# Splitting the normalisation's two-scalar multiply, and moving one window's scores ahead of another's transposes

## Chip, cores, metric

The kernel runs on the eight cores of one Trainium2 chip, each with 1024 of the 8192 tokens. The metric is the time on the device, in microseconds, of the slowest core. The cores do not exchange data.

## The reference

One transformer layer with a sliding-window attention and a quantised feed-forward network beside each other, both on the same layer-normalised input:

```
xn  = layernorm(x)                       # x: 8192 x 4096, f32
Q   = xn @ Wq.T   (32 heads of 128);  K = xn @ Wk.T;  V = xn @ Wv.T   (one head, shared)
Qr, Kr = rope(Q), rope(K)
for each window i of 512 tokens, starting every 256:
    a    = sigmoid(Qr[i:i+512] @ Kr[i:i+512].T / sqrt(128))
    a    = a / sum(a, axis=-1)
    wout = a @ V[i:i+512]
    out  = (1 - alpha) * out + alpha * wout    # where two windows overlap
y = x + out @ Wo.T + ffn(xn)             # ffn: silu(xn@Wg) * (xn@Wu) @ Wd, 4-bit weights with scales
```

The row sum divides each row of `a`, and `alpha` (a ramp over 256 tokens) blends the two windows that cover a token. Both are one number per row of `a`.

## The kernel before

Each part of the layer is a block of its own: scales, layer norm, K and V projections (all to 279.5 us), attention (279.5 to 1838.5 us), output projection, gate and up (to about 4760 us), down projection. Only the attention block is touched by the change.

A `Plan` holds for each engine a list of operations with their semaphore waits, and replays it in exactly that order: each engine's queue is in order, and an operation that waits holds everything behind it on that engine. An operation with `fence=True` is followed by a tiny memset (VectorE, line 71) or memzero (ScalarE, line 73) on the same engine, and it is this that raises the semaphore; in the trace, a release by "DVE fb_v L71" or "ACT fb_s L73" is thus a release by the operation before it. `chain(v, ins)` raises a semaphore with the instruction and has VectorE wait for it before its next one.

Attention runs over 32 heads. Five windows cover a core's tokens: windows 0 and 4 have two chunks of 128 queries, windows 1, 2 and 3 four, so 16 chunks a head. A chunk passes through:

- `win_scores` (lines 560 to 603): one matmul of 128 queries against 512 keys (L568) into bank 2 or 3 in turn; on ScalarE the sigmoid (L579), which also gives the row sums in `rs_sb` by a second instruction; on VectorE the normalisation `c_pp`: the reciprocal of the sum (L594), then the chunk in `p_sb` times the reciprocal times the blend weight in `sb_blend` (L596). In window 4 a mask product (L590) and a new row sum (L592) come first. A score matmul waits until the sigmoid two chunks before it is done.
- `win_transposes` (605 to 645): four 128x128 transposes on TensorE (L616) into bank 4 or 5 in turn, and their evacuation into `pt_sb` by ScalarE (L639) for the even chunks and VectorE (L638) for the odd ones. A bank is free again when its evacuation is done.
- `av_block` (647 to 681): 12 matmuls (L659) with V for 512 tokens, then a copy to `at_sb` on VectorE (L676). Block 0 takes windows 0, 1 and 2, block 1 takes 2, 3 and 4.

For the next head, `q_proj` (498) is 32 matmuls of 512 columns for each half of the tokens (L504), and `q_rot_rope` (524) two matmuls (L529) into banks 4 and 5 and six VectorE products and sums (L541, L543, L546). The buffer `p_sb` has two halves, for windows 0, 2, 4 and for windows 1, 3; a sigmoid waits until the transposes of the chunk that had its place are done. `pt_sb` has three slots, for windows 0 and 3, 1 and 4, and 2.

The order is written out by hand in the loop over heads (687 to 708). The weights of a head are loaded by one DMA on the GpSimd queue (L493), a head ahead.

Of the kernel before, what the change touches and what calls it, by code (L numbers as in the profile page):

```python
# [15 lines left out]
ALU = mybir.AluOpType  # L16
# [68 lines left out]
def build_nc():  # L85
# [40 lines left out]
    with st:  # L126
# [4 lines left out]
        sb_blend = E(nc.sbuf_tensor("sb_blend", [128, 20], F32))  # L131
# [9 lines left out]
        def bankbf(i):  # L141
            return pbank[i][:, :].bitcast(BF16)
# [14 lines left out]
        def chain(v, ins):  # L157
            chain_n[0] += 1
            ins.then_inc(s_ch.h, 1)
            v.wait_ge(s_ch.h, chain_n[0])  # L160
# [265 lines left out]
        with contextlib.ExitStack() as st2:  # L426
# [3 lines left out]
            with contextlib.ExitStack() as st2c:  # L430
# [14 lines left out]
                rc_sb = E2c(nc.sbuf_tensor("rc_sb", [128, 8], F32))  # L445
                sv_sb = E2c(nc.sbuf_tensor("sv_sb", [128, 8], F32))
# [43 lines left out]
                def wq_load(h):  # L490
                    par = h % 2
                    pl.op("gpsimd",
                          lambda g, par=par, h=h: g.dma_start(wq[par][:, :],  # L493
                                                              t_wqt[h]),
                          waits=[(s_qpe, 2 * (h - 1))],
                          incs=[(s_wqd[par], 16)])
# [63 lines left out]
                def win_scores(h, w):  # L560
                    nonlocal sg_i
                    par = h % 2
                    nqc = W_NQC[w]
                    for c in range(nqc):
                        bki = 2 + (sg_i % 2)
                        pl.op("tensor",
                              lambda t, w=w, c=c, bki=bki, par=par:
                              t.matmul(pbank[bki][:, :],  # L568
                                       qr_sb[par][:, W_QOFF[w] + c * 128:
                                                  W_QOFF[w] + c * 128 + 128],  # L570
                                       krt[:, 256 * w:256 * w + 512],
                                       start=True, stop=True),
                              waits=[(s_qr, rope_val[h]), (s_sg, sg_i - 1)],
                              incs=[(s_sc, 1)])
                        pw = p_sb[w % 2]
                        rcol = (w % 2) * 4 + c
                        pl.op("scalar",
                              lambda s, c=c, bki=bki, pw=pw, rcol=rcol:
                              s.activation(pw[:, c * 512:(c + 1) * 512],  # L579
                                           pbank[bki][:, :], AF.Sigmoid,  # L580
                                           bias=0.0, scale=SCALE,
                                           accum_out=rs_sb[:, rcol:rcol + 1]),
                              waits=[(s_sc, s_sc.v),
                                     (s_pt, pchunk_free[(w % 2, c)])],
                              incs=[(s_sg, 1)], fence=True)

                        def c_pp(v, w=w, c=c, pw=pw, rcol=rcol):
                            sl = slice(c * 512, (c + 1) * 512)
                            if w == 4:
                                chain(v, v.tensor_mul(  # L590
                                    pw[:, sl], pw[:, sl], sb_w4m[:, :]))
                                chain(v, v.reduce_sum(  # L592
                                    rs_sb[:, rcol:rcol + 1], pw[:, sl], AX.X))
                            chain(v, v.reciprocal(rc_sb[:, rcol:rcol + 1],  # L594
                                                  rs_sb[:, rcol:rcol + 1]))
                            return v.tensor_scalar(  # L596
                                pw[:, sl], pw[:, sl], rc_sb[:, rcol:rcol + 1],
                                sb_blend[:, w * 4 + c:w * 4 + c + 1],
                                ALU.mult, ALU.mult)
                        pl.op("vector", c_pp, waits=[(s_sg, s_sg.v)],  # L600
                              incs=[(s_ps, 1)], fence=True)
                        ps_of_chunk[(h, w, c)] = s_ps.v
                        sg_i += 1

                def win_transposes(h, w):
                    nonlocal pt_i
                    nqc = W_NQC[w]
                    slot = PT_SLOT[w]
                    for c in range(nqc):
                        bki = 4 + (pt_i % 2)  # L610
                        fs, fv = tbank_free[pt_i % 2]

                        def c_tp(t, c=c, bki=bki, pw=p_sb[w % 2]):
                            ins = None
                            for kc in range(4):
                                ins = t.transpose(  # L616
                                    bankbf(bki)[:, kc * 128:(kc + 1) * 128],
                                    pw[:, c * 512 + kc * 128:
                                       c * 512 + kc * 128 + 128],
                                    sb_id[:, :])  # L620
                            return ins
                        tw = [(s_ps, ps_of_chunk[(h, w, c)]), (fs, fv)]
                        if c == 0:
                            tw.append((s_av, slot_free[slot]))
                        pl.op("tensor", c_tp, waits=tw, incs=[(s_pt, 1)])
                        pchunk_free[(w % 2, c)] = s_pt.v

                        eng = "vector" if pt_i % 2 else "scalar"
                        psem = s_pv_v if pt_i % 2 else s_pv_a

                        def c_te(o, c=c, bki=bki, slot=slot, eng=eng):
                            dap = pt_sb[slot][:, :].rearrange(
                                "p (k q) -> p k q", q=512)[
                                :, :, c * 128:c * 128 + 128]
                            sap = bankbf(bki)[:, 0:512].rearrange(
                                "p (k q) -> p k q", q=128)
                            if eng == "vector":
                                return o.tensor_copy(dap, sap)  # L638
                            return o.activation(dap, sap, AF.Copy,  # L639
                                                bias=0.0, scale=1.0)  # L640
                        pl.op(eng, c_te, waits=[(s_pt, s_pt.v)],
                              incs=[(psem, 1)], fence=True)
                        tbank_free[pt_i % 2] = (psem, psem.v)
                        pt_i += 1
                    pv_after_win[(h, w)] = (s_pv_a.v, s_pv_v.v)
# [41 lines left out]
                for h in range(NH):  # L687
                    if h + 1 < NH:
                        wq_load(h + 1)
                    win_scores(h, 0)  # L690
                    if h + 1 < NH:
                        q_proj(h + 1, 0)
                    win_scores(h, 1)
                    win_transposes(h, 0)
                    if h + 1 < NH:
                        q_proj(h + 1, 1)
                    win_scores(h, 2)
                    win_transposes(h, 1)
                    win_transposes(h, 2)
                    av_block(h, 0)  # L700
                    if h + 1 < NH:
                        q_rot_rope(h + 1)
                    win_scores(h, 3)
                    win_scores(h, 4)
                    win_transposes(h, 3)
                    win_transposes(h, 4)
                    av_block(h, 1)
                    sc_after_head[h] = s_sc.v
# [462 lines left out]
```

How the kernel before makes its waits and increments, by code:

```python
        def replay(obj, recs, eng):  # L61
            for waits, emit, incs, fb in recs:
                for h, val in waits:
                    obj.wait_ge(h, val)
                ins = emit(obj)
                if fb is not None:
                    buf, fcnt = fb
                    c = fcnt[0] % 2048
                    fcnt[0] += 1
                    if eng == "vector":
                        ins = obj.memset(buf[0:1, c:c + 1], 0.0)
                    else:
                        ins = obj.memzero(buf[0:1, c:c + 1])
                for h, n in incs:
                    ins.then_inc(h, n)
# [81 lines left out]
        def chain(v, ins):  # L157
            chain_n[0] += 1
            ins.then_inc(s_ch.h, 1)
            v.wait_ge(s_ch.h, chain_n[0])
# [823 lines left out]
                    def f_mm(t, ic=ic, ici=ici, par=par, hs=hs):  # L984
                        ins = None
                        for tc in range(8):
                            if ic == 0 and hs > 0:
                                t.wait_ge(s_fev.h, 8 * (hs - 1) + tc + 1)
                            ins = t.matmul(
                                pbank[tc][:, :],
                                ytl[par][:, ici * TOWN + tc * 128:
                                         ici * TOWN + (tc + 1) * 128],
                                dqb[par][:, ici * 512:(ici + 1) * 512]
                                .bitcast(BF16),
                                start=(ic == 0), stop=(ic == NIC - 1))
                        return ins
```

## Time and profile before

| | us |
|---|---|
| median of 5 runs | 6756.9 |
| lowest, highest of them | 6489.47, 7149.11 |
| the profiled execution | 6501.56 |
| span of its slowest core (core 3) | 6500.0 |
| spans of the eight cores | 6445.4 to 6500.0 |
| TensorE busy in the span | 5296.4 (81%) |
| VectorE busy | 2117.4 (33%) |
| ScalarE busy | 796.5 (12%) |

How to read the rows that follow: PE is TensorE's matmuls, PEld its weight loads, DVE is VectorE, ACT is ScalarE, POOL is GpSimd. A line of the timeline has the start in us, the duration in us, engine, line, operation, output and inputs by the program's names (buffer numbers left out), the shapes, and how many instructions were joined (x8); in brackets stands how long the engine was idle before it and what ended that. In a group's line the idle time before it stands behind the bar.

### The profile page before, as it was taken

How to read it: one execution, taken by the hardware profiler on the slowest of the kernel's cores; microseconds unless marked ns; L12 is line 12 of the kernel's file. 1: busy time of each engine (PE TensorE's matmuls, PEld its weight loads, DVE VectorE, ACT ScalarE, POOL GpSimd, SP SyncE). 2: the span in 40 equal slices, each digit the busy share in tenths (PEclk: the TensorE clock that was granted, in tenths of full speed). 3: DMA queues.
4: the chain of work that ended last, by engine and by line, in shares of the span. 5: the costliest groups of instructions: out<-in, count | busy, mean ns of one | idle time of the engine just before them, and what ended most of it. 6: DMA issues, size and time to landing. Idle time of an engine off the chain costs nothing. (4 is left out here: it accounts for less than half of the span.)

```text
span 6500.0 us, 73231 instructions; the slowest of 8 cores (6445.4 to 6500.0 us)
## 1 busy us (share of the span) xinstructions
PE 5296.4 (81%) x26831; PEld 2633.0 (41%) x26831; DVE 2117.4 (33%) x4115; ACT 796.5 (12%) x2647; POOL 456.2 (7%) x781
## 2 busy tenths in 40 slices
PE   1566767667678979999999999999977877686778
PEld 1433333333357854444444444444433323332323
DVE  4243343343320113333333333333322222222223
ACT  4233333333310000000000000000000000000000
POOL 0000000000000000000000000000011111111111
PEclk7777877878789999999999999999988988898889
DMA  5211111111034455555566655555679999999998
GB/s 187 47 26 20 22 25 20 26 21 20 14 75 93 101 123 157 159 161 161 162 165 165 165 160 157 161 161 161 164 191 241 233 232 239 246 240 242 244 243 216
DMA packets 315605, 917.53 MB, mean 141 GB/s; under 512 B 20224, under 2 KB 124800, under 8 KB 262912
## 3 DMA queue, kind: packets, MB, share of 16 engines
q0 software_dynamic: 183056, 673.27, 43.5%
q1 hardware_dynamic: 132208, 239.59, 11.8%
q8 instruction: 229, 3.75, 0.2%
q14 instruction: 112, 0.92, 0.1%
HBM read 1194.31 MB, written 58.21 MB: 193 GB/s over the span
## 5 line engine op out<-in xcount | busy, mean ns | idle before, releaser
L989 PE MATMUL pb<-dqb,ytl 128*128 128x512 bf16 x5504 | 1278.0, 394 | 437.7 <-DVE fb_v L71 437.2
L851 PE MATMUL pb<-xnt,gq 128*128 128x512 bf16 x5504 | 1203.5, 379 | 29.2 <-DVE fb_v L71 29.2
L851 PE MATMUL pb<-xnt,uq 128*128 128x512 bf16 x5504 | 1202.0, 379 | 0.0
L989 PEld LDWEIGHTS pb<-dqb,ytl 128*128 128x128 bf16 x5504 | 547.9, 100 | 1167.7 <-issue 578.9
L828 DVE SCALAR_TENSOR_TENSOR gq<-gq,gb 128x4096 bf16<-128x4096 int16 x86 | 380.6, 4426 | 1409.2 <-DMA gb<-gss 1409.2
L851 PEld LDWEIGHTS pb<-xnt,gq 128*128 128x128 bf16 x5504 | 538.8, 98 | 679.9 <-issue 31.6
L851 PEld LDWEIGHTS pb<-xnt,uq 128*128 128x128 bf16 x5504 | 538.6, 98 | 649.3
L971 DVE SCALAR_TENSOR_TENSOR dqb<-dqb,db 128x2048 bf16<-128x2048 int16 (+1 forms) x176 | 394.4, 2244 | 1179.4 <-DMA db<-dss 1179.4
L743 PE MATMUL pb<-wo,at_sb 128*128 128x256 bf16 x4096 | 463.4, 277 | 62.6 <-DVE fb_v L71 44.6
L504 PE MATMUL pb<-xnt,wq 128*128 128x512 bf16 x2048 | 461.1, 384 | 10.4 <-DMA wq<-wqt 10.4
L743 PEld LDWEIGHTS pb<-wo,at_sb 128*128 128x128 bf16 x4096 | 406.5, 99 | 119.7 <-issue 66.5
L616 PE MATMUL pb<-sb_id,p_sb 128*128 128x128 bf16 x2048 | 230.2, 267 | 261.1 <-DVE fb_v L71 189.8
L834 DVE SCALAR_TENSOR_TENSOR uq<-uq,ub 128x4096 bf16<-128x4096 int16 x86 | 380.2, 4421 | 0.0
L864 ACT ACTIVATE sg<-pb 128x512 f32<-128x512 f32 x172 | 103.0, 599 | 2237.5 <-PE pb L851 2237.5
L579 ACT ACTIVATE p_sb<-pb 128x512 bf16<-128x512 f32 x512 | 299.2, 584 | 317.7 <-PE pb L568 313.9
L568 PE MATMUL pb<-krt,qr_sb 128*128 128x512 bf16 x512 | 184.0, 401 | 155.9 <-ACT fb_s L73 151.3
L504 PEld LDWEIGHTS pb<-xnt,wq 128*128 128x128 bf16 x2048 | 200.6, 99 | 254.2 <-issue 26.5
L616 PEld LDWEIGHTS pb<-sb_id,p_sb 128*128 128x128 bf16 x2048 | 159.4, 116 | 340.3 <-issue 336.0
L659 PE MATMUL pb<-pt,v_sb 128*128 128x256 bf16 (+1 forms) x768 | 222.7, 475 | 50.5 <-DVE fb_v L71 49.7
L594 DVE RECIPROCAL rc_sb<-rs_sb 128x1 f32<-128x1 f32 x512 | 83.0, 162 | 453.8 <-ACT fb_s L73 441.4
L596 DVE TENSOR_SCALAR p_sb<-p_sb,rc_sb,sb_blend 128x512 bf16<-128x512 bf16 x512 | 211.3, 413 | 57.3 <-DVE rc_sb L594 2.7
L946 POOL DMA_DIRECT2D dqb<-dqt x176 | 130.7, 743 | 1325.5 <-PE pb L989 1167.1
(69 smaller groups left out, 2093.4 us busy)
## 6 DMA issues: line engine op xcount, KB each, us to landing
ytl<-ytb SPq DMA_DIRECT2D x168, 1024.0 KB, 13.6
gq<-gqt POOLq DMA_DIRECT2D x86, 1024.0 KB, 9.0
uq<-uqt POOLq DMA_DIRECT2D x86, 1024.0 KB, 13.5
gb<-gss POOLq DMA_DIRECT2D x86, 1024.0 KB, 15.5
ub<-uss POOLq DMA_DIRECT2D x86, 1024.0 KB, 17.5
dqb<-dqt POOLq DMA_DIRECT2D x168, 512.0 KB, 20.9
db<-dss POOLq DMA_DIRECT2D x168, 512.0 KB, 22.3
wq<-wqt POOLq DMA_DIRECT2D x32, 1024.0 KB, 8.9
```

What stands on the lines that cost most here:

```text
L504: ins = t.matmul(pbank[ts][:, :], wq[par][:, j * 128:(j + 1) * 128], xnt[:, j * TOWN + ts * 512: j * TOWN + ts * 512 + 512], start=(j == 0 ...
L568: t.matmul(pbank[bki][:, :], qr_sb[par][:, W_QOFF[w] + c * 128: W_QOFF[w] + c * 128 + 128], krt[:, 256 * w:256 * w + 512], start=True, sto ...
L579: s.activation(pw[:, c * 512:(c + 1) * 512], pbank[bki][:, :], AF.Sigmoid, bias=0.0, scale=SCALE, accum_out=rs_sb[:, rcol:rcol + 1]),
L596: return v.tensor_scalar(pw[:, sl], pw[:, sl], rc_sb[:, rcol:rcol + 1], sb_blend[:, w * 4 + c:w * 4 + c + 1], ALU.mult, ALU.mult)
L616: ins = t.transpose(bankbf(bki)[:, kc * 128:(kc + 1) * 128], pw[:, c * 512 + kc * 128: c * 512 + kc * 128 + 128], sb_id[:, :])
L659: ins = t.matmul(pbank[6 + bp][:, do:do + n], v_sb[:, (2 * w + kc) * 128: (2 * w + kc + 1) * 128], pt_sb[slotw][:, kc * 512 + so: kc * 512 ...
L743: ins = t.matmul(pbank[bki][:, 0:256], at_sb[:, j * TOWN + tc * 128: j * TOWN + tc * 128 + 128], wo[par][:, j * 256:(j + 1) * 256], start= ...
L828: lambda v, par=par: v.scalar_tensor_tensor(gq[par][:, :].bitcast(BF16), gq[par][:, :], -8.0, gb[par][:, :], ALU.add, ALU.mult),
L834: lambda v, par=par: v.scalar_tensor_tensor(uq[par][:, :].bitcast(BF16), uq[par][:, :], -8.0, ub[par][:, :], ALU.add, ALU.mult),
L851: ins = t.matmul(pbank[bki][:, :], src[:, j * 128:(j + 1) * 128].bitcast(BF16), xnt[:, j * TOWN + ts * 512: j * TOWN + ts * 512 + 512], st ...
L971: lambda v, par=par, nm=nm: v.scalar_tensor_tensor(dqb[par][:, 0:nm * 512].bitcast(BF16), dqb[par][:, 0:nm * 512], -8.0, db[par][:, 0:nm * ...
L989: ins = t.matmul(pbank[tc][:, :], ytl[par][:, ici * TOWN + tc * 128: ici * TOWN + (tc + 1) * 128], dqb[par][:, ici * 512:(ici + 1) * 512] ...
```

## The change

Two edits in the attention block.

In `c_pp` the normalisation of a chunk was one `tensor_scalar` with two per-row operands, the reciprocal and the blend weight. Now a product of these two columns (128x1) is written to `sv_sb` first, chained like the reciprocal, and the chunk is then multiplied by that one column. `sv_sb` was allocated before and not used. It is done for each of the 512 chunks.

In the loop over heads `win_scores(h, 3)` stood after the first AV block and the next head's rope; now it stands between the transposes of window 1 and those of window 2. The call adds to three queues, TensorE's (4 matmuls), ScalarE's (4 sigmoids) and VectorE's (4 normalisations), and its place moves in all three. It issues no DMA.

```diff
@@ -593,10 +593,11 @@
                                     rs_sb[:, rcol:rcol + 1], pw[:, sl], AX.X))
                             chain(v, v.reciprocal(rc_sb[:, rcol:rcol + 1],
                                                   rs_sb[:, rcol:rcol + 1]))
-                            return v.tensor_scalar(
-                                pw[:, sl], pw[:, sl], rc_sb[:, rcol:rcol + 1],
-                                sb_blend[:, w * 4 + c:w * 4 + c + 1],
-                                ALU.mult, ALU.mult)
+                            chain(v, v.tensor_mul(
+                                sv_sb[:, rcol:rcol + 1], rc_sb[:, rcol:rcol + 1],
+                                sb_blend[:, w * 4 + c:w * 4 + c + 1]))
+                            return v.tensor_scalar_mul(
+                                pw[:, sl], pw[:, sl], sv_sb[:, rcol:rcol + 1])
                         pl.op("vector", c_pp, waits=[(s_sg, s_sg.v)],
                               incs=[(s_ps, 1)], fence=True)
                         ps_of_chunk[(h, w, c)] = s_ps.v
@@ -696,11 +697,11 @@
                         q_proj(h + 1, 1)
                     win_scores(h, 2)
                     win_transposes(h, 1)
+                    win_scores(h, 3)
                     win_transposes(h, 2)
                     av_block(h, 0)
                     if h + 1 < NH:
                         q_rot_rope(h + 1)
-                    win_scores(h, 3)
                     win_scores(h, 4)
                     win_transposes(h, 3)
                     win_transposes(h, 4)
```

## Rows read from the trace of the kernel before

**Rows 1.** Spans and mean granted clock of the cores (the profiled execution).

```profile
core 3: 6500.0 us, clock 0.898
```

**Rows 2.** Busy time by engine in the attention stage; columns as in its first line.

```profile
core 3: us, PE busy (x) PEld busy (x) DVE busy (x) ACT busy (x) POOL busy (x), PEclk, DMA share, GB/s
...
279.50:1838.50 1559.00, 1086.79 (x5440) 523.75 (x5440) 619.98 (x2528) 575.50 (x2177) 16.91 (x32) 0.78 0.12 21
```

**Rows 3.** Waits in 300 to 1830 us: total us, times, longest us.

```profile
PE pb L616 <- DVE fb_v L71: 189.8, 140, 4.1
```

**Rows 4.** VectorE groups by line and shape: busy us, mean ns, idle before.

```profile
L596 DVE TENSOR_SCALAR p_sb<-p_sb,rc_sb,sb_blend 128x512 bf16<-128x512 bf16 x512 | 211.3, 413 | 57.3 <-DVE rc_sb L594 2.7
...
L594 DVE RECIPROCAL rc_sb<-rs_sb 128x1 f32<-128x1 f32 x512 | 83.0, 162 | 453.8 <-ACT fb_s L73 441.4 <-issue 0.3
...
L272 DVE TENSOR_SCALAR xnb<-xst,stnm,strs 128x4096 bf16<-128x4096 f32 x12 | 29.0, 2413 | 1.3
L590 DVE TENSOR_TENSOR p_sb<-p_sb,sb_w4m 128x512 bf16<-128x512 bf16 x64 | 26.9, 420 | 0.2
...
L238 DVE TENSOR_SCALAR stnm<-st1v 128x1 f32<-128x1 f32 x12 | 1.8, 154 | 1.3
```

**Rows 5.** Timeline of core 3: head in steady state, window 2 to first AV block.

```profile
906.34 0.53 POOL L493 DMA_DIRECT2D wq<-wqt  x1 [47.48 <-PE pb L504]
...
906.48 0.57 ACT L579 ACTIVATE p_sb<-pb 128x512 bf16<-128x512 f32 x1
...
907.34 0.16 DVE L594 RECIPROCAL rc_sb<-rs_sb 128x1 f32<-128x1 f32 x1 [6.98 <-ACT fb_s L73]
...
907.61 0.41 DVE L596 TENSOR_SCALAR p_sb<-p_sb,rc_sb,sb_blend 128x512 bf16<-128x512 bf16 x1
...
908.59 0.58 ACT L579 ACTIVATE p_sb<-pb 128x512 bf16<-128x512 f32 x1
...
910.06 0.42 DVE L638 COPY pt<-pb 128x512 bf16<-128x512 bf16 x1
...
910.63 0.38 PE L616 MATMUL pb<-sb_id,p_sb 128*128 128x128 bf16 x4 [0.18 <-DVE fb_v L71]
...
914.58 3.57 PE L659 MATMUL pb<-pt,v_sb 128*128 128x512 bf16 x12 [0.79 <-DVE fb_v L71]
```

**Rows 6.** Same timeline: window 3 scores to the second AV block and next projection.

```profile
918.74 0.59 PE L568 MATMUL pb<-krt,qr_sb 128*128 128x512 bf16 x2
...
919.27 0.60 ACT L579 ACTIVATE p_sb<-pb 128x512 bf16<-128x512 f32 x1 [5.13 <-PE pb L568]
...
923.36 0.16 DVE L594 RECIPROCAL rc_sb<-rs_sb 128x1 f32<-128x1 f32 x1
...
923.96 0.16 DVE L594 RECIPROCAL rc_sb<-rs_sb 128x1 f32<-128x1 f32 x1
...
925.77 0.42 DVE L590 TENSOR_TENSOR p_sb<-p_sb,sb_w4m 128x512 bf16<-128x512 bf16 x1
...
929.61 0.42 DVE L638 COPY pt<-pb 128x512 bf16<-128x512 bf16 x1
...
931.45 0.58 PE L616 MATMUL pb<-sb_id,p_sb 128*128 128x128 bf16 x4 [0.26 <-DVE fb_v L71]
...
932.14 0.42 DVE L638 COPY pt<-pb 128x512 bf16<-128x512 bf16 x1 [0.84 <-PE pb L616]
...
932.83 3.31 PE L659 MATMUL pb<-pt,v_sb 128*128 128x512 bf16 x12 [0.79 <-DVE fb_v L71]
...
936.41 7.07 PE L504 MATMUL pb<-xnt,wq 128*128 128x512 bf16 x32
```

**Rows 7.** Granted clock (third column from the right) in 2 us stretches.

```profile
914.00:916.00 2.00, 1.42 (x4) 0.58 (x5) 0.32 (x2) 0.14 (x2) 0.00 (x0) 0.50 0.02 4
...
936.00:938.00 2.00, 2.00 (x12) 0.94 (x10) 1.20 (x4) 1.44 (x6) 0.00 (x0) 1.00 0.00 0
```

**Rows 8.** Timeline, first head: a projection that starts at the lower clock.

```profile
302.51 9.63 PE L504 MATMUL pb<-xnt,wq 128*128 128x512 bf16 x32
```

## Prediction

> **What bounds the kernel now.** First the cores' spans: the slowest, core 3, took 6500.0 us [rows 1], and the profiled execution as a whole 6501.56 us. The sum below is made against that. The median shown, 6756.9 us, is 255 us above it because identical executions of this kernel scatter from 6489 to 7149 us; the change can't touch that scatter, so the forecast is for an execution like the profiled one, and what carries over to any other is the difference of about +44 us.
>
> Next the busy times by stage. The change lies only in the attention stage, 279.5 to 1838.5 us, 1559 us long [rows 2]. There TensorE is busy 1087 us, VectorE 620, ScalarE 576: no engine is full, so the stage is a chain of waits handed between three in-order queues, and a sum of busy times says little. A head takes 48.0 us (0.53 + 47.48 from one weight load's issue to the next, [rows 5]). In it TensorE runs two projections of some 7 us [rows 6], behind which VectorE and ScalarE catch up unseen; the rest is exposed. The view of the waits names the largest hole inside that rest: transposes (L616) held by VectorE's fences, 189.8 us, the longest single wait 4.1 us [rows 3]. The timeline shows where it is. After the rope of the next head ends, VectorE starts window 3's normalisations at 923.36, one each 0.60 us, then window 4's two from 925.77, 1.92 us each ((929.61 - 925.77) / 2), and only then the evacuation at 929.61 that frees a bank for the next transposes [rows 6]. VectorE's queue is thus what sets the end in the second half of a head; in the first half (906 to 914.6) it is the ScalarE sigmoids, then evacuations in turn with transposes [rows 5].
>
> **Edit 1: the split of the normalisation.** It removes 512 two-pointer TENSOR_SCALAR of 413 ns and adds 512 products of two 128x1 columns and 512 one-pointer TENSOR_SCALAR. The new small product is not in the trace; the nearest row is RECIPROCAL on 128x1, 162 ns, and with its chained wait the next instruction starts 0.27 us after it (907.34 to 907.61) [rows 4, 5]. So +0.27 us per chunk. The one-pointer form is not there either. With no pointer and one element TENSOR_SCALAR takes 154 ns; L590 is 420 ns, so (420 - 154) / 512 = 0.52 ns per element. L272, two pointers and 4096 f32 elements, takes 2413 ns; at 0.52 that leaves 283 ns fixed. Taking the same 283 off L596's 413 leaves 130 ns, 0.25 per element: it already runs at twice L590's rate, and what the pointers cost is 283 - 154 = 129 ns [rows 4]. Dropping one pointer saves between 0 and 129 ns; I take half, 0.06, as one of two goes. Net **d = +0.21 us per chunk**, bounds 0.14 and 0.27. VectorE's cadence goes from 0.60 to 0.81 us, and that passes ScalarE's 0.70 (906.48 to 908.59 over three) [rows 5, 6]: from here on VectorE is late where sigmoids were.
>
> The page VectorE: DVE Perf Modes of the Trainium skill (section Side-by-side: where the cycles go) has no term for pointers: a quarter of the elements in cycles plus about 158, 298 ns for 512 bf16 elements. The row says 413, so the trace does not agree as it stands. By the page the new form would save 0.115 us, d would be 0.155, and the sum below would give about 6528 in place of 6546.
>
> Sixteen chunks a head carry d, but windows 0 and 1 (six chunks) are normalised beside a 7 us projection, where VectorE is mostly idle: nothing there. Without that cover they would cost 6 x 0.21 = 1.3 us a head.
>
> **Edit 2: window 3's scores go ahead of window 2's transposes.** The four matmuls, four sigmoids, and four normalisations keep their work and change place in all three queues; no DMA moves, and SP and POOL are not passed. Queued behind them now: on TensorE window 2's transposes and the first AV block; on ScalarE two of window 2's evacuations; on VectorE the other two, then the copy of the AV result and the rope. What they no longer stand in front of: window 4's scores and normalisations. Both sides must be walked, with both edits in.
>
> First half, start as in [rows 5] (window 2's first reciprocal 907.34):
> - four chunks at 0.81 instead of sigmoid-paced: VectorE's first evacuation at 910.58 (was 910.06).
> - transposes of window 1's last chunk 0.57 later (910.06 to 910.63): 911.15; four of them issue in some 0.23 us: window 3's scores at 911.38.
> - first sigmoid +0.53 (918.74 to 919.27 [rows 6]): 911.91; first reciprocal +0.86 (906.48 to 907.34 [rows 5]): 912.77.
> - four chunks at 0.81: window 2's first evacuation on VectorE 916.01. ScalarE's, behind sigmoids at 0.70, comes earlier and isn't last.
> - transposes +0.57, last evacuation +0.69 (931.45 to 932.14), AV block +0.69 (932.14 to 932.83) [rows 6]: 917.96, where it was 914.58 [rows 5]. **The first AV block is 3.38 us later.**
>
> Second half: copy and rope follow the AV block as now, so VectorE is free at 923.36 + 3.38 = 926.74. Window 3's four chunks (2.41 us) are gone from here. Window 4 costs 2 x (1.92 + 0.21) = 4.26: the gating evacuation is at 931.00 instead of 929.61. From there to the AV block (3.22 us) and the projection nothing changes [rows 6]. **Net +1.39 us a head.** Thirty-one heads have a rope: 31 x 1.39 = 43; the last, with no rope to hide behind, loses about 1. 6501.6 + 44 = **6546 us**.
>
> The same walk with d = 0 (sigmoid-paced: 2.11 us over three and a matmul at the lower clock, 0.1 more) puts the AV block at 916.95 and the evacuation at 929.6: the move alone is worth 0, since what the tail gains the middle pays, ScalarE's sigmoids having been hidden beside the rope before. Edit 1 alone would be 0.52 + 6 x 0.21 = 1.78 us a head, 57 us. Together a change of d by 0.01 shifts a head by 0.10 us (ten chunks in series), so d = 0.14 gives 0.69 a head, 22 us, 6523; d = 0.27 gives 1.99, 63 us, 6565.
>
> **Rivals.**
> 1. *The small product hides, or is cheap* (the step of d fails): VectorE keeps 0.60 to 0.70. Then 6502, no change. For it: L616's waits name VectorE only for 189.8 of 1559 us [rows 3]. Against: each chunk's product stands between two chained instructions, and six to ten chunks are walked in series.
> 2. *The clock comes out lower.* TensorE's granted clock changes between its two levels inside each head: 0.50 (1.2 GHz) at 914 to 916, after the thinly filled stretch of transposes, and 1.00 (2.4 GHz) at 936 to 938, after the solid AV block [rows 7]. A projection that starts at the lower level took 9.63 us in the first head against 7.07 [rows 6, 8]. If the later AV block moves the rise into the projection, a head loses up to 2.56 us more: (1.39 + 2.56) x 31 = 122, 6624 us.
> 3. *Faster: the clock stays up through the first AV block.* Window 3's scores fill the hole ahead of it. Its 12 matmuls hold 4096 columns, eight times 512; at the projection's 7.07 / 32 = 0.22 us they would take 1.77 us instead of 3.57 [rows 5, 6]. A head would be 1.80 - 1.39 = 0.41 us faster, 13 us: 6488. It decides from a gain of 1.39 a head. Against: the new scores are paced by the cadence 0.7 to 0.8 us with 0.2 to 0.4 of work each, as thin as the transposes before which the clock fell.
>
> **How the numbers follow.** Forecast (6523 to 6565 by the bounds of d, slop in the walk of 0.4 us a head included: 6510 to 6580): 0.60. Rival 1: 0.15. Rival 2, full or part: 0.15. Rival 3: 0.10. The range 6495 to 6625 leaves out rival 3 and the ends of rival 2. A measurement of this kernel tells about 2%, 135 us, from no change, and that is 4.2 us a head: faster by that needs three times rival 3, 0.02; slower needs rival 2 and the upper d together, 0.06; within 2%: 0.92.
>
> **What would show it.** Right: the product at about 160 ns and L596's successor near 350 ns; reciprocals in window 4's stretch as before plus 0.2 us; the 4 us hole of transposes after the rope still there but without window 3 in it; AV block 1 starting 3 to 3.5 us later after window 2's scores; a head of 49.4 us. Wrong: a one-pointer form of 290 or 413 ns (then the bounds of d); the hole gone but the head no shorter; projections that take 8 us or more, or first AV blocks of 1.8 us (rivals 2 and 3); or a stage outside 279 to 1840 us that changes its length at all.

## The result, and the profile after

The changed kernel is slower, by 1.7%. Its time over that of the kernel before is 1.0167, 95% interval 1.0134 to 1.0199: about 108 us more, where 44 were forecast. The six runs have a median of 6596.78 us; the profiled execution took 6593.62 us against 6501.56, 92 us more. In some executions of every kernel here several cores, mostly those of one die, are granted a lower TensorE clock and the time is up to 11% longer; such executions stand in no comparison of times below, and such cores (those of one die in `move_late` and `reorder`, cores 2 to 5 in `split_w34`) in no length of a head.

The experiments are read mainly by two measures. *Attention* is the time from the first to the last score matmul of the stage: 1515 to 1522 us before (cores 3, 7, 0, 4), 1609.3 to 1609.6 after (cores 3, 7, 0), so 88 to 94 us more. *A head* is the distance between the starts of two first AV blocks, the mean of 30: 48.25 us before (48.19 to 48.32 on three cores), 51.17 after (51.17 to 51.18), +2.9 us where +1.39 was forecast.

The stage in the changed kernel (core 7, the slowest; the columns are those of [rows 2]):

```profile
core 7: us, PE busy (x) PEld busy (x) DVE busy (x) ACT busy (x) POOL busy (x), PEclk, DMA share, GB/s
...
279.50:1838.50 1559.00, 1087.60 (x5142) 516.88 (x5142) 618.65 (x2847) 533.02 (x2043) 15.86 (x30) 0.74 0.12 22
```

TensorE's and VectorE's busy times in these 1559 us have hardly moved since [rows 2] (1087 and 620), but TensorE got fewer matmuls done in them, 5142 for 5440, and the granted clock went from 0.78 to 0.74. It belongs to the difference, as will be seen.

VectorE's groups, to be laid beside [rows 4]:

```profile
L599 DVE TENSOR_SCALAR p_sb<-p_sb,sv_sb 128x512 bf16<-128x512 bf16 x512 | 180.5, 353 | 56.4 <-DVE sv_sb L596 1.7
...
L594 DVE RECIPROCAL rc_sb<-rs_sb 128x1 f32<-128x1 f32 x512 | 81.9, 160 | 469.7 <-ACT fb_s L73 461.1 <-DVE rs_sb L592 0.9 <-issue 0.2
L596 DVE TENSOR_TENSOR sv_sb<-rc_sb,sb_blend 128x1 f32<-128x1 f32 x512 | 81.4, 159 | 55.3 <-DVE rc_sb L594 2.9
```

The one-pointer form takes 353 ns (413 before), the product 159. In the timeline the product adds 0.27 us to a chunk. Here is first the second half of a head, as in [rows 6], up to window 2's first score of the next, and then the first half of that next head up to its first AV block, as in [rows 5] (core 7; L617, L639, L660 are the lines that were L616, L638, L659):

```profile
913.14 0.42 DVE L590 TENSOR_TENSOR p_sb<-p_sb,sb_w4m 128x512 bf16<-128x512 bf16 x1
...
917.39 0.42 DVE L639 COPY pt<-pb 128x512 bf16<-128x512 bf16 x1
...
919.91 0.42 DVE L639 COPY pt<-pb 128x512 bf16<-128x512 bf16 x1 [0.84 <-PE pb L617]
...
920.60 3.57 PE L660 MATMUL pb<-pt,v_sb 128*128 128x512 bf16 x12 [0.79 <-DVE fb_v L71]
...
924.82 7.69 PE L504 MATMUL pb<-xnt,wq 128*128 128x512 bf16 x32
...
942.54 0.59 PE L568 MATMUL pb<-krt,qr_sb 128*128 128x512 bf16 x2
```

```profile
944.24 0.16 DVE L594 RECIPROCAL rc_sb<-rs_sb 128x1 f32<-128x1 f32 x1 [6.50 <-ACT fb_s L73]
...
945.05 0.16 DVE L594 RECIPROCAL rc_sb<-rs_sb 128x1 f32<-128x1 f32 x1
...
947.69 0.42 DVE L639 COPY pt<-pb 128x512 bf16<-128x512 bf16 x1
...
948.26 0.58 PE L617 MATMUL pb<-sb_id,p_sb 128*128 128x128 bf16 x4 [0.71 <-DVE fb_v L71]
...
948.64 1.05 PE L568 MATMUL pb<-krt,qr_sb 128*128 128x512 bf16 x2
...
949.42 0.60 ACT L579 ACTIVATE p_sb<-pb 128x512 bf16<-128x512 f32 x1 [1.10 <-PE pb L568]
...
950.29 0.16 DVE L594 RECIPROCAL rc_sb<-rs_sb 128x1 f32<-128x1 f32 x1 [0.92 <-ACT fb_s L73]
...
951.11 0.16 DVE L594 RECIPROCAL rc_sb<-rs_sb 128x1 f32<-128x1 f32 x1
...
953.56 0.42 DVE L639 COPY pt<-pb 128x512 bf16<-128x512 bf16 x1
...
955.50 3.57 PE L660 MATMUL pb<-pt,v_sb 128*128 128x512 bf16 x12 [0.79 <-DVE fb_v L71]
```

From window 2's first score to the AV block it is now 955.50 - 942.54 = 12.96 us; before it was 914.58 - 905.63 = 8.95, with the AV block of [rows 5] and this score matmul (core 3):

```profile
905.63 0.59 PE L568 MATMUL pb<-krt,qr_sb 128*128 128x512 bf16 x2
```

Reciprocals come 0.81 us apart (944.24, 945.05), as forecast. From there one sees something that the walk had not: the transposes at 948.26 take 0.58 us where those at 910.63 took 0.38 [rows 5], and the score pair behind them 1.05 where 0.59 had been. The projection at 924.82 takes 7.69 us in place of 7.07 [rows 6]. The granted clock (third column from the right) at the two places, and below it that of the kernel before (core 3) at the second of them:

```profile
924.00:926.00 2.00, 2.00 (x6) 0.70 (x5) 0.97 (x4) 1.25 (x6) 0.00 (x0) 0.50 0.00 0
926.00:928.00 2.00, 2.00 (x10) 0.88 (x9) 0.99 (x7) 0.18 (x2) 0.00 (x0) 0.98 0.00 0
...
944.00:946.00 2.00, 1.33 (x10) 0.66 (x10) 1.33 (x9) 1.99 (x10) 0.00 (x0) 1.00 0.75 94
946.00:948.00 2.00, 0.58 (x4) 0.34 (x4) 1.50 (x9) 1.18 (x6) 0.00 (x0) 0.64 0.97 201
948.00:950.00 2.00, 1.44 (x6) 0.56 (x6) 0.53 (x4) 0.90 (x4) 0.00 (x0) 0.50 1.04 217
```

```profile
910.00:912.00 2.00, 1.29 (x16) 0.96 (x16) 0.90 (x6) 0.73 (x3) 0.00 (x0) 0.96 1.15 238
912.00:914.00 2.00, 1.20 (x10) 0.78 (x8) 0.53 (x3) 1.17 (x4) 0.00 (x0) 0.50 0.53 111
```

It rises to its upper level only at about 926, more than a microsecond into the projection; before, it was at 1.00 from 936 on, with the projection starting at 936.41 [rows 6, 7]. It falls at about 946.5, 4 us after window 2's first score; before, it fell at about 911.9, 6 us after.

What is left of the 108 us is outside the stage. The down projection took 1686 to 1693 us before and 1701 to 1716 after, on the same cores; on the cores read of the other kernels it lies between 1666 and 1726 us with no relation to what was changed in attention. In `split_only`, which has the same attention loss, it took 1665 to 1695 us on the eight cores. Whether its part here is more than such scatter was not settled.

### The profile page after: what moved, and what is told of

It is laid out like the page before. It is cut to its first block and busy times, and to the rows that moved or that the text cites. A ratio compares the mean times of both kernels' runs of the same rounds, so it can differ in the third digit from the quotient of the medians.

```text
span 6592.1 us, 74255 instructions; the slowest of 8 cores (6550.7 to 6592.1 us)
## 1 busy us (share of the span) xinstructions
PE 5357.3 (81%) x26831; PEld 2653.5 (40%) x26831; DVE 2155.6 (33%) x4627; ACT 788.2 (12%) x2647; POOL 456.2 (7%) x781
## 5 line engine op out<-in xcount | busy, mean ns | idle before, releaser
L852 PE MATMUL pb<-xnt,gq 128*128 128x512 bf16 x5504 | 1203.6, 379 | 28.4 <-DVE fb_v L71 28.4
L617 PE MATMUL pb<-sb_id,p_sb 128*128 128x128 bf16 x2048 | 250.4, 281 | 320.9 <-DVE fb_v L71 244.6
L617 PEld LDWEIGHTS pb<-sb_id,p_sb 128*128 128x128 bf16 x2048 | 172.6, 122 | 417.4 <-issue 415.4
L568 PE MATMUL pb<-krt,qr_sb 128*128 128x512 bf16 x512 | 219.2, 485 | 121.4 <-ACT fb_s L73 114.3
L660 PE MATMUL pb<-pt,v_sb 128*128 128x256 bf16 (+1 forms) x768 | 228.5, 485 | 51.0 <-DVE fb_v L71 51.0
L807 POOL DMA_DIRECT2D gq<-gqt x86 | 45.9, 534 | 2219.5 <-PE pb L852 2159.7
## 6 DMA issues: line engine op xcount, KB each, us to landing
ub<-uss POOLq DMA_DIRECT2D x86, 1024.0 KB, 17.2
```

The lines of the kernel that those rows point to most:

```text
L568: t.matmul(pbank[bki][:, :], qr_sb[par][:, W_QOFF[w] + c * 128: W_QOFF[w] + c * 128 + 128], krt[:, 256 * w:256 * w + 512], start=True, sto ...
L617: ins = t.transpose(bankbf(bki)[:, kc * 128:(kc + 1) * 128], pw[:, c * 512 + kc * 128: c * 512 + kc * 128 + 128], sb_id[:, :])
L660: ins = t.matmul(pbank[6 + bp][:, do:do + n], v_sb[:, (2 * w + kc) * 128: (2 * w + kc + 1) * 128], pt_sb[slotw][:, kc * 512 + so: kc * 512 ...
L852: ins = t.matmul(pbank[bki][:, :], src[:, j * 128:(j + 1) * 128].bitcast(BF16), xnt[:, j * TOWN + ts * 512: j * TOWN + ts * 512 + 512], st ...
```

## The experiments

Each kernel is changed in the attention loop alone. The table gives a head in us (mean of 30), its two parts (first AV block to the second, and from there to the next head's first), the granted clock over 600 to 1600 us, and attention where it was read. "Sum" is what the prediction's walk gives per head over the kernel before. The two parts are read on cores whose trace has all twelve matmuls of both AV blocks.

| kernel | sum | head | AV0 to AV1 | AV1 to AV0 | clock | attention |
|---|---|---|---|---|---|---|
| before | 0 | 48.25 | 18.25 | 30.0 | 0.79 | 1518 |
| changed | +1.39 | 51.17 | 16.4 | 34.8 | 0.73 | 1609 |
| split_only | +1.78 | 51.1 | 19.65 | 31.45 | 0.73 | 1608 |
| move_only | 0 | 48.7 | 15.9 | 32.8 | 0.79 | 1532 |
| no_product | -0.1 | 48.0 | 15.8 | 32.2 | 0.81 | 1511 |
| split_w01 | 0 | 48.05 | 18.2 | 29.8 | 0.79 | 1511 |
| split_w2 | +0.52 | 48.7 | 18.2 | 30.5 | 0.79 | |
| split_w4 | +0.42 | 49.3 | 18.8 | 30.55 | 0.76 | 1551 |
| split_w3 | +0.84 | 49.8 | 19.1 | 30.7 | 0.76 | 1567 |
| split_w34 | +1.26 | 50.8 | 19.6 | 31.2 | 0.75 | |
| fill_after | | 45.6 to 46.0 | 14.0 to 14.8 | 31.3 to 31.6 | 0.99 | |
| fill_tail | | 47.8 | 15.95 | 31.85 | 0.89 | |
| fill_before | | 44.4 | 15.95 | 28.4 | 0.99 | 1397 |
| fill_split | | 46.3 to 46.5 | 17.2 | 29.05 to 29.25 | 0.98 | |
| move_late | -1.8 | 48.1 | 15.3 | 32.75 | 0.76 | |
| reorder | | 41.1 | 8.5 | 32.6 | 0.83 | 1289 |
| reorder_fill | | 39.5 | 8.0 | 31.5 | 0.97 | 1243 |

### Each edit alone

`split_only` has the first hunk of the diff and the old order of the loop; `move_only` has the second hunk and the old `tensor_scalar`.

> Only the split of the normalisation, in the order of before. Queue theory (VectorE's longer cadence is all there is): 0.52 us in the first half and 6 x 0.21 in the second, 1.8 us a head, +57 us against the kernel before, projections at 7.07 us. Clock theory (the lower TensorE clock lasts longer where the engine's work is spread thinner): the same 57 us plus what a later end of the second half does to the clock, so +60 to +100 us, with projections above 7.1 us. If the edit is cheap: under +20 us.

> Only the new place of window 3's scores, normalisation with two pointers as before. Queue theory: 0, since the first AV block comes 2.4 us later and the second half is 2.4 us shorter. Clock theory: the thin stretch of scores in the first half brings the fall of the clock forward and the rise after the second AV block comes inside the projection, 1.2 to 1.6 us a head: +37 to +50 us, projections of 7.4 us or more, and a share of low clock per head as in the changed kernel (27 of 51 us, before 20.5 of 48).

The split alone gave 6570.5 and 6614.9 us against 6470.4 and 6488.2 of the kernel before on the same chip, and heads of 51.1 us: the whole loss of the changed kernel, 2.9 us a head, where the sum of its parts said 1.78. The move alone gave 6477.6, 6480.7 and 6509.4 us; a head is 0.4 us longer. The forecast of nothing was near, and the 37 to 50 us that a clock theory put on the move did not come. So the loss beyond the sum comes with the split. The first projection of one head of `split_only` (timeline of core 1, the slowest):

```profile
919.51 7.88 PE L504 MATMUL pb<-xnt,wq 128*128 128x512 bf16 x32
```

In the kernel before, 56 of the 61 projections after the first head's took 7.07 us [rows 6]; here the first one of every head from the fifth on took 7.6 to 7.9, its second still 7.07.

### The product taken out

The chunk is multiplied by the reciprocal alone; this kernel leaves the blend weight out, so overlapping windows are summed unblended. Its sum is about -0.1, since of the chunks only window 4's two would then go at VectorE's pace.

```diff
-    chain(v, v.tensor_mul(sv_sb[..], rc_sb[..], sb_blend[..]))
-    return v.tensor_scalar_mul(pw[:, sl], pw[:, sl], sv_sb[..])
+    return v.tensor_scalar_mul(pw[:, sl], pw[:, sl], rc_sb[..])
```

> The changed kernel without the small product: the chunk is multiplied by the reciprocal alone, the blend weight is left out of the computation (so overlapping windows are summed unblended). VectorE has one instruction a chunk less. Queue theory: about the time of the kernel before, 0 to -10 us against it. Clock theory: as move_only less 0.06 us a chunk, +25 to +45 us against before.

6458.2, 6461.5 and 6464.2 us, heads of 48.0 us, clock 0.81. The order is that of the changed kernel, so neither the new place of window 3's scores nor the later first AV block loses the 3 us; it comes with the 16 products of a column a head. The clock theory, as I had put it with the loss on the move, asked for 25 to 45 us above the kernel before; these three runs lie 6 to 30 us below its two, 6470.4 and 6488.2.

### The split in some windows only

```diff
+    if w in (3, 4):      # or (0, 1), (2,), (3,), (4,)
+        chain(v, v.tensor_mul(sv_sb[..], rc_sb[..], sb_blend[..]))
+        return v.tensor_scalar_mul(pw[:, sl], pw[:, sl], sv_sb[..])
     return v.tensor_scalar(pw[:, sl], pw[:, sl], rc_sb[..], sb_blend[..], ALU.mult, ALU.mult)
```

> The split of the normalisation in windows 0 and 1 only (6 of 16 chunks), order of before. These stand beside a projection. If the projection hides them: 0, within 10 us of before. If they aren't hidden or they move the clock: 6 x 0.21 = 1.3 us a head, +40 us, or the full step of the split, +85 us.

> The split in window 2 only (4 chunks, first half of the head). Queue theory: 0.52 us a head, +17 us. Clock theory with a step: the first half is where the clock falls, so the fall comes before window 3's work and a head jumps to the 51 us of the changed kernel: +85 us. Clock theory without a step: +17 to +45 us.

> The split in windows 3 and 4 only (6 chunks, second half of the head). Queue theory: 1.26 us a head, +40 us. Clock theory: the second AV block ends later against the rise of the clock, so that the projection begins at the lower level: heads of 51 us, +85 us; without a step +40 to +80 us.

Later, to tell a gradual answer from a step:

> The split in window 4 only (2 chunks, order of before): 0.42 us later in the second half. If the time follows the queues: heads of 48.7 us (before 48.3). If a head's length is a step, set by whether the projection still begins at the upper clock: 48.3 to 48.8 us, with more heads near 50 than before but most still near 47.8.

> The split in window 3 only (4 chunks): 0.84 us later in the second half. By the queues 49.15 us a head. By a step: between the 48.7 of smaller delays and the 50.7 of windows 3 and 4 together (1.26 us); above 49.6 says that the step lies under 0.84 us, under 49.2 that it lies above.

Windows 0 and 1 cost nothing, as forecast with the projections as their cover. Window 2, the one dose in the first half, costs about its sum in the mean, 0.45 for 0.52. In the second half every dose costs more than itself: 1.05 for 0.42, 1.5 for 0.84, 2.5 for 1.26. The clock falls with it, 0.79 to 0.76 to 0.75. Against the kernel before, window 4 alone gave a ratio of 1.0047 (1.0021 to 1.0072), window 3 alone 1.0064 (1.0035 to 1.0093). For window 3 the half in which the delay lies grew by 0.9 us, about as summed; the other 0.6 lies in the half behind it, in which nothing had been changed.

In the mean of thirty heads there is no step. Head by head there is one. All but the first head (29 distances) are of two kinds: in a short head the first projection takes 7.07 us, in a long one 7.3 us or more. Here is one of each, with the second AV block (L667) and the projection behind it (`split_w4`, core 3), the long one first:

```profile
1092.78 3.57 PE L667 MATMUL pb<-pt,v_sb 128*128 128x512 bf16 x12 [0.79 <-DVE fb_v L71]
...
1097.00 7.82 PE L504 MATMUL pb<-xnt,wq 128*128 128x512 bf16 x32
```

```profile
1143.28 3.36 PE L667 MATMUL pb<-pt,v_sb 128*128 128x512 bf16 x12 [0.79 <-DVE fb_v L71]
...
1146.91 7.07 PE L504 MATMUL pb<-xnt,wq 128*128 128x512 bf16 x32
```

| kernel (core) | sum | long heads of 29 | mean of the short, us | mean of the long, us |
|---|---|---|---|---|
| before (7) | 0 | 4 | 48.0 | 49.75 |
| split_w2 (6) | +0.52 | 8 | 48.35 | 49.85 |
| split_w4 (3) | +0.42 | 13 | 48.6 | 50.25 |
| split_w3 (7) | +0.84 | 17 | 48.9 | 50.4 |
| split_w34 (7) | +1.26 | 26 | 49.25 | 51.0 |
| split_only (1) | +1.78 | 28 | 49.3 (one head) | 51.2 |
| changed (3) | +1.39 | 25 | 49.6 | 51.45 |
| changed (7) | +1.39 | 29 | | 51.2 |

The short heads of the second-half doses pay about the sum: 0.6, 0.9 and 1.25 us for 0.42, 0.84 and 1.26. A long head takes 1.5 to 1.85 us more than a short one of the same kernel, and what a delay changes beyond its sum is how many heads are long. The mean of many heads turns that into what looks like a gradual doubling. The move alone lengthens few heads: 8 of 29 are long in `move_only` (core 1), 2 in `no_product` (core 3). What makes one head long and the next one short in the same kernel was not traced.

### Dummy matmuls that keep TensorE busy

If the excess is the clock's, more work on TensorE in the holes should shorten a head. The dummies go into the PSUM bank of the coming AV block, whose first matmul overwrites them; they change no result.

```diff
+    def fill(n, bank=6):
+        def c_f(t): # n times
+            t.matmul(pbank[bank][:, :], sb_id[:, :], krt[:, 0:512], start=True, stop=True)
+        pl.op("tensor", c_f, waits=[(s_ate, ...)])
     # win_scores and win_transposes, ahead of chunk c of window w:
+    fill(SCF.get((w, c), 0)); fill(TRF.get((w, c), 0))
```

> The changed kernel with 41 dummy matmuls a head (128x512, into the bank of the coming AV block, overwritten by it) put on TensorE's queue ahead of scores and transposes that wait. They compute nothing that is used. Queue theory: no gain, dummy work ahead of the waiting instructions makes a head longer or leaves it, 0 to +3 us a head against the changed kernel. Clock theory: the clock stays at its upper level through a head; the AV blocks take 1.8 us in place of 3.57, the projections 7.07, so 3.5 to 5 us a head less than the changed kernel, that is 6430 to 6490 us, faster than before as well.

> The changed kernel with dummy matmuls only in the second half of a head: 26 ahead of the transposes of windows 3 and 4, none in the first half. Clock theory: the second AV block takes 1.8 us and the projection behind it 7.07, the first AV block stays at 3.57; a head of 48.4 to 49 us in place of 51.2, about -75 us against the changed kernel, i.e. level with the kernel before. Queue theory: nothing gained, 51 us or more.

> The kernel before with 39 dummy matmuls a head ahead of the scores and transposes that wait, their results unused. Clock theory: AV blocks of 1.7 to 1.9 us in place of 3.3 to 3.57, heads of 44 to 45.5 us in place of 48.3, so 90 to 130 us less: 6360 to 6400 us. Queue theory: no gain, or longer by the dummies' own time (39 x 0.22 = 8.6 us a head at most).

> The split alone in the order of before, with exactly the 39 dummy matmuls a head of the filled kernel before (44.41 us a head). If what the split costs beyond the sum of its instructions is the clock: with the clock held up it costs the sum, 1.5 to 1.8 us a head, so 45.9 to 46.2 us. If it costs something else: 2.8 us as without the dummies, 47.2 us.

The dummies are 45 a head in `fill_after`, 40 in `fill_before` and `fill_split`, and 28 in `reorder_fill` below; the expectations miscount them as 41, 39 and 25. The changed kernel with them took 6386.7 and 6392.2 us, 200 us less than without and 90 less than the kernel before; a head fell from 51.2 to 45.6 to 46.0 us. The second half of a head in `fill_tail` (core 2; L501 the dummies, L636 transposes, L679 AV, L521 the projection, L586 scores) and its clock over 1000 us:

```profile
910.52 3.57 PE L679 MATMUL pb<-pt,v_sb 128*128 128x512 bf16 x12 [0.79 <-DVE fb_v L71]
...
915.16 3.19 PE L501 MATMUL pb<-krt,sb_id 128*128 128x512 bf16 x14
...
921.21 1.89 PE L501 MATMUL pb<-krt,sb_id 128*128 128x512 bf16 x8
...
926.40 1.90 PE L679 MATMUL pb<-pt,v_sb 128*128 128x512 bf16 x12 [0.79 <-DVE fb_v L71]
...
928.57 7.07 PE L521 MATMUL pb<-xnt,wq 128*128 128x512 bf16 x32
```

```profile
600.00:1600.00 1000.00, 768.33 (x4101) 366.95 (x4099) 431.87 (x1993) 372.27 (x1428) 11.12 (x21) 0.89 0.13 23
```

The first AV block, with no dummies ahead of it, takes 3.57 us as ever, the second 1.90, and the projection behind it 7.07. The head is 3.4 us shorter than the changed kernel's, 6453.8 and 6461.1 us in all. Only TensorE's queue was added to, and no instruction was taken out; what differs in the AV block and the projection is the clock. No head of `fill_tail` is a long one. The kernel before gains in the same way, 44.4 us a head, 6397.5 and 6465.6 us. `fill_split` has exactly the dummies of `fill_before`, and so prices the split with the clock held at 0.98 to 0.99:

```profile
600.00:1600.00 1000.00, 841.78 (x4742) 397.07 (x4740) 438.20 (x1789) 402.25 (x1532) 11.68 (x22) 0.99 0.13 25
```

```profile
600.00:1600.00 1000.00, 816.33 (x4551) 384.05 (x4549) 444.56 (x2060) 386.91 (x1474) 11.63 (x22) 0.98 0.13 24
```

It costs 46.4 - 44.4 = 2.0 us a head instead of 2.9. Of that, some 0.4 is still the second AV block, 2.7 to 2.8 us in the mean there against 2.3 to 2.4, since in more of the heads it takes 3.0 to 3.5 us in place of 1.9. That leaves 1.6, for 1.78 in the sum. I had expected 45.9 to 46.2 and it came slightly above. With the clock held up nothing is left that the instructions don't explain, within some 0.2 us a head.

### Better orders

`move_late` puts window 3's scores behind window 2's transposes, ahead of the first AV block. `reorder` puts window 4's there too, and moves the rope behind the last transposes, beside the second AV block; the first projection is split in two so that its first 16 matmuls hide the rope's rest. Both keep the two-pointer `tensor_scalar`.

```diff
-    win_scores(h, 0); q_proj(h + 1, 0)
+    q_proj_a(h + 1, 0)            # matmuls 0 to 15
+    win_scores(h, 0); q_proj(h + 1, 0, NG // 2)
     ...
     win_transposes(h, 1); win_transposes(h, 2)
-    av_block(h, 0); q_rot_rope(h + 1)
-    win_scores(h, 3); win_scores(h, 4)
-    win_transposes(h, 3); win_transposes(h, 4)
+    win_scores(h, 3); win_scores(h, 4); av_block(h, 0)
+    win_transposes(h, 3); win_transposes(h, 4); q_rot_rope(h + 1)
     av_block(h, 1)
```

> Two-pointer normalisation; window 3's scores stand behind window 2's transposes and ahead of the first AV block, so that their normalisations run while TensorE does that block. The block comes 0.6 us later, the second half loses 2.4 us of normalisations: -1.8 us a head by the queues, heads of 46.5 us, -58 us against before. If the clock step works against it (each head stays at 47.8 or goes to 51): no gain, 0 to +90 us.

> Two-pointer normalisation; scores of windows 3 and 4 ahead of the first AV block, the next head's rope moved behind window 4's transposes and beside the second AV block, its rest hidden by the first 16 matmuls of a projection that is split in two. Queue theory: VectorE no longer gates the second half; a head of 42 to 44 us at the same clock pattern, -140 to -200 us against before. If the waits only move (transposes against ScalarE's evacuations): 46 us, -70 us.

> The same with 25 dummy matmuls a head ahead of waiting scores and transposes. Clock theory: AV blocks of 1.8 us, another 2.5 to 4 us a head less than the reordered one, 38.5 to 41 us a head, about 6200 to 6270 us. If the clock needs nothing more once the order is dense: as the reordered kernel, or longer by up to 1 us a head.

`move_late` brought a head of 48.1 us, not 46.5: the second half is shorter by 2.9 us, the first half longer by 2.7, with the clock at 0.76. Its 1.8 us by the queues all but vanished, and I did not take its first half apart. `reorder` did better than expected: 41.1 us a head. The part between the AV blocks, 18.25 us before, is 8.5 now: window 4's normalisations run beside the first AV block, the rope beside the second, and behind the first VectorE has little left but evacuations. Its best run took 6239.1 us; the ratio is 0.962 (0.937 to 0.987), so it is faster, and how much is not well measured. The dummies take another 1.6 us off a head, less than the 2.5 to 4 expected, probably because the denser order already runs at 0.83; best run 6207.8 us. Both beat the kernel before and the changed one.

## Why the prediction was wrong

**The price of the instructions: right.** The product 159 ns with 0.27 us to the next instruction, the one-pointer form 353 ns (350 taken), d = 0.21, the cadence 0.81 us. One of L596's two pointers was worth 60 ns; the half of 129 was a choice between two bounds, and it fell well. By the page VectorE: DVE Perf Modes of the Trainium skill (section Side-by-side: where the cycles go) the new form would take 298 ns, an estimate; the trace says 353, so it does not agree for a form with a pointer operand.

**Windows 0 and 1 hidden: right** (`split_w01`).

**Second half, -1.99 us: right.** Measured 16.4 - 18.25 = -1.85. From the first mask product (913.14) to the gating evacuation (917.39) it is 4.25 us, 4.26 forecast.

**First half, +3.38 us: 0.6 short.** In the heads shown it is 12.96 - 8.95 = 4.01. Placed on the same start, the walk had VectorE's first evacuation at 910.58 and it came at 910.78; window 3's scores at 911.38 and they came at 911.73; the first sigmoid at 911.91, it came at 912.51. The first 0.2 lies between the third and the fourth reciprocal (945.86 and 946.88), 1.02 us apart in place of 0.81, and I did not trace why; the other 0.4 is TensorE at the lower clock, with transposes of 0.58 us and a score pair of 1.05. From the first reciprocal (950.29) to the evacuation (953.56) the forecast 3.24 us took 3.27.

**"From there to the AV block (3.22 us) and the projection nothing changes": this is the step that failed.** The queues hold nothing new there, but the clock does. The second AV block to the projection is 924.82 - 920.60 = 4.22 us where it was 3.58 [rows 6], and the projection takes 7.69 for 7.07: 1.3 us a head. With the 0.4 above that is 1.7 of the 1.9 us by which these two heads differ from the forecast (51.24 - 47.98 = 3.26 for 1.39). Over thirty heads 1.5 is missing, and the two kinds of heads account for it: on core 7, 29 of 29 heads are long where 4 were, 25/29 x 1.75 = 1.5, and 1.39 + 1.5 is the 2.9 measured. The four short heads of core 3 take 49.6 us, close to the 49.4 that the prediction gave for every head. The walk took every duration from a short head of the kernel before, and the durations carried its clock; I let the clock enter only as a rival, with a chance of 0.15. The view was at hand: 0.78 over the stage [rows 2] says that the clock is low for some 44% of it ((1 - 0.78) / 0.5), so a delay that changes where TensorE's work lies can shift that share, and it needed a term.

**The move alone, 0: nearly right** (+0.4). **The split alone, 57 us: wrong**, 2.9 us a head for 1.78, by the same term.

**Rival 2: right in kind.** The rise did move into the projection, head by head, in 25 to 29 of 29. It costs the projection 0.6 us and a head 1.5 to 1.85, not 2.56. The earlier fall in the first half I had not thought of. Rival 1 and rival 3 are out: the product doesn't hide, and the first AV block took 3.57 us in nearly every head.

**The range** ended at 6625 us and holds the profiled 6593.62. It does so by the width added for rival 2: the time lies above the 6510 to 6580 of the forecast itself, and the sum gave 44 us where 92 to 108 were measured.

Shown: the excess over the sum comes with the split, mostly from doses in the second half; it comes with a lower granted clock, in heads whose first projection starts before the clock is up; and it mostly goes when TensorE's holes are filled. Not shown: why a given head is long or short, why window 2's dose makes fewer heads long than window 4's smaller one, and the down projection's part.

## What to carry to other kernels

Where the granted clock of a stage is well below 1, durations read from its trace are those of its present rhythm; a delay on another engine can then cost itself plus what the shifted rhythm takes from the clock, here, in the second half of a head, about as much again. A mean over repetitions hides how: look at them one by one before calling an answer gradual. Look for the engine that is queued behind work nobody waits for, and give it that work beside a block of TensorE's: the rope and the normalisations beside the AV blocks took 7 us off a 48 us head. Filling TensorE's holes with work that is thrown away is a quick test of how much of a stage is clock, and here was even a gain.

## What the runs showed of the hardware

A `tensor_scalar` on 128x512 bf16 takes 413 ns with two pointer operands and 353 with one. The same 12 matmuls of an AV block take 3.57 us at a granted clock of 0.50 and 1.90 at 1.00 (`fill_tail`, first and second block), and which of the two it is was changed by dummy work ahead of them alone. And 40 matmuls a head whose results nobody reads made a head 3.9 us shorter, the stage 120 us.
